# Reciprocal standard deviations: square root on ScalarE and reciprocal on VectorE in place of GpSimd's power, with four warm-up products fewer, in an attention and routed-FFN block

## Chip, cores and metric

The kernel runs on the 8 cores of one Trainium2 chip, one batch entry of 1024 tokens by 256 features on each core, with no exchange between cores. The metric is the device time in microseconds of the slowest core.

Engine names: PE is TensorE, DVE is VectorE, ACT is ScalarE, POOL is GpSimd, SP is SyncE, which here only issues transfers.

## What is computed

x has the shape (8, 1024, 256). Everything is float32.

```
xn  = (x - mean(x)) / sqrt(var(x) + 1e-5)                  over the 256 features
out = x + attention(xn) + ffn(xn)

attention: 32 heads of 8 features, linear (no softmax): a = q k^T, ctx = a v,
           group norm of ctx over each head and all tokens, then the output matrix
ffn:       x_mixed = k0 * x[s-1] + k1 * x[s] + k2 * x[s+1]  (per feature)
           h = x_mixed @ W1[p] + b1[p]                      9 paths of 64 features
           path = argmax( tanh(x_mixed @ Wo1 + bo1) @ Wo2 + bo2 )
           y = h[path] @ W2[path] + b2[path]
           z = xn + y;  (z - mean(z)) * rsqrt(var(z) + 1e-5) * gamma + beta
```

Two kinds of reciprocal standard deviations are the subject: those of the tokens x (for xn) and those of z. A third, of the heads, stays as it is.

## The kernel before

Each engine has its own hand-written list of calls; semaphores tie them together, and within an engine everything runs in the order of its list. The 1024 tokens of a core are 8 tiles of 128, taken as 4 pairs. Because the attention is linear, it is folded into one 256x256 matrix: PE builds the gram matrix of xn (`gram_tile`, L958), from it the maps, and at the end multiplies xn by the finished matrix (`attention`). The path of a token is chosen early (`router`, `scores`, `choose`, `route`, `choices`), the hidden features are masked with it (`mask`), split into a high and a low part (`hidden_high`, `hidden_low`), and multiplied by W2 (`ffn`, L921, L1041, L1042).

**The x stage.** SP and ACT each issue the transfers of four tiles of x. For each pair, DVE computes statistics per tile (`x_statistics`, L538), aggregates them to mean and variance and adds epsilon (`x_variance`, L545 and L547); POOL raises the sum to the power -1/2 (`x_pow`, L284); DVE multiplies with minus the mean (`x_offset`, L552); then ACT normalises the even tile (`normalise_even`, L362) and POOL the odd one (`normalise_odd`, L292). PE takes the tiles into the gram matrix and transposes them (`transposes`, L946), ACT copies the transposes out of PSUM (`transposed`, L368) and multiplies the centre tap (`center`, L375), and DVE adds the left and the right tap (`mix_left`, `mix_right`). `hidden` (L997) multiplies by W1. SP issues the transfer of W1 (w_sb, L264) only after tile 5 of x has landed.

**Warm-up.** Before any data is there, PE multiplies zeros sixteen times (`warm_up`, L1162, `WARM` at the top of the file); the first `gram_tile` stands behind them.

**Tables of ACT.** `load_table` (L461) runs a tanh of one column right after ACT has issued its transfers, so that the table of functions is loaded there. Tanh is used for the router; the other activations of the kernel are copies and linear maps.

**The router.** ACT's list reads `attention_high(0)` (a copy of 128x1024, L423), `router(0)` (tanh, L382), `mixed_high(0)`. `scores(0)` of PE (L1011) waits for the router's result. Later `choices(1)` (L387) copies the chosen paths of the second half for `mask`.

**The z stage.** For each pair, when `ffn` is done, DVE adds xn (`z_rows`), aggregates the moments and adds epsilon (`z_moments`, L775 and L777), subtracts the mean and multiplies by gamma in two products (L780); POOL raises to the power -1/2 (`z_pow`, L321); DVE multiplies with that and adds x (`combine`, L790) and then the attention's part (`add_attention`, L798; `add_attention_half`, L805). SP stores.

The ends of the lists of PE and DVE are:

```
attention(3, 0)                    # PE
attention(3, 1)
combine(3)                         # DVE
add_attention_half(3, 0)
add_attention_half(3, 1)
```

Of the kernel before, what the change touches and what calls it, by code (L numbers as in the profile page):

```python
# [23 lines left out]
ROW_PARTS = 65  # L24
WARM = 16

# [22 lines left out]
def block_kernel(nc, x, early, late, w1, w2, attn_w, out):  # L49
# [21 lines left out]
    with ctx:  # L71
        def sb(name, shape, dt=F32):
            return ctx.enter_context(nc.sbuf_tensor(name, shape, dt))
# [17 lines left out]
        row_bias = sb("row_bias", [ROW_PARTS, D])  # L91
        minus_half = sb("minus_half", [P, 1])
        warm = sb("warm", [P, 512], BF16)
        warm_out = sb("warm_out", [P, 1])
# [17 lines left out]
        x_mv = sb("x_mv", [P, TILES, 2])  # L112
        x_var = sb("x_var", [P, TILES])
        x_rstd = sb("x_rstd", [P, TILES])
# [23 lines left out]
        z_mv = sb("z_mv", [P, TILES, 2])  # L138
        z_var = sb("z_var", [P, TILES])
        z_rstd = sb("z_rstd", [P, TILES])  # L140
# [55 lines left out]
        def before(n):  # L196
# [9 lines left out]
        dve_done = sem("dve_done")  # L206
        (var_ready, rstd_ready, x_shift_ready, xn_even_ready, xn_odd_ready, t_ready, xnT_ready, center_ready, xm_ready,
         prep_ready) = [sem(n) for n in (
             "var_ready", "rstd_ready", "x_shift_ready", "xn_even_ready", "xn_odd_ready", "t_ready", "xnT_ready",
             "center_ready", "xm_ready", "prep_ready")]  # L210
# [7 lines left out]
             "path_rows_ready")]  # L218
        (ffn_ready, z_ready, z_var_ready, z_rstd_ready, combined, attn_ready, out_ready, xnT_hi_ready,
         xnT_lo_ready) = [sem(n) for n in (  # L220
             "ffn_ready", "z_ready", "z_var_ready", "z_rstd_ready", "combined", "attn_ready",
             "out_ready", "xnT_hi_ready", "xnT_lo_ready")]
# [15 lines left out]
        def pair(p):  # L238
            return slice(2 * p, 2 * p + 2)
# [40 lines left out]
        def _(pool):  # L280
            def x_pow(p):

                pool.wait_ge(var_ready, p + 1)
                nc.gpsimd.tensor_tensor(x_rstd[:, pair(p)], x_var[:, pair(p)], minus_half[:, :].to_broadcast([P, 2]),  # L284
                                        ALU.pow).then_inc(rstd_ready, 1)

            def normalise_odd(p):
# [30 lines left out]

            def z_pow(p):
                pool.wait_ge(z_var_ready, p + 1)  # L320
                nc.gpsimd.tensor_tensor(z_rstd[:, pair(p)], z_var[:, pair(p)], minus_half[:, :].to_broadcast([P, 2]),  # L321
                                        ALU.pow).then_inc(z_rstd_ready, 1)

            pool.dma_start(early_sb[:, :], early).then_inc(early_in, 16)
            pool.wait_ge(half_made, 1)
            x_pow(0)
            normalise_odd(0)
            x_pow(1)
            normalise_odd(1)
            x_pow(2)  # L330
            normalise_odd(2)
            x_pow(3)
            normalise_odd(3)
# [13 lines left out]
            hidden_low(7)  # L347
            z_pow(0)
            hidden_low(8)
            hidden_low(9)  # L350
            z_pow(1)
            z_pow(2)
            z_pow(3)

        @block.scalar
        def _(act):
            def normalise_even(p):

                act.wait_ge(x_shift_ready, p + 1)
                act.nop(nofuse=True)  # L360
                t = 2 * p
                nc.scalar.activation(xn[:, t, 0:D], x_sb[:, t, :], ACT.Identity, bias=x_shift[:, t:t + 1],  # L362
                                     scale=x_rstd[:, t:t + 1]).then_inc(xn_even_ready, 1)
# [94 lines left out]

            def load_table():
                act.wait_ge(half_made, 1)  # L460
                nc.scalar.activation(warm_out[:, :], minus_half[:, :], ACT.Tanh)  # L461

# [5 lines left out]

            load_inputs()
            load_table()  # L470
            normalise_even(0)
            normalise_even(1)
            transposed(0)
            center(0, 0, 1)
            center(0, 1, 1)
            normalise_even(2)
# [9 lines left out]
            center(2, 1, 2)  # L486
            attention_high(0)
            router(0)
            mixed_high(0)
# [17 lines left out]
            bias(5)  # L507
            bias(6)
            choices(1)
            hidden_high(3)  # L510
# [8 lines left out]
            turned_map()  # L519
            hidden_high(9)  # L520
            output_matrix()

        @block.vector
        def _(dve):
# [15 lines left out]
            def x_variance(p):  # L540

                dve.wait_ge(dve_done, max(after["x", 2 * p], after["x", 2 * p + 1]))
                dve.nop(nofuse=True)
                for t in (2 * p, 2 * p + 1):
                    last = nc.vector.bn_aggr(x_mv[:, t, :], x_stats[:, t, :])  # L545
                link(last)
                nc.vector.tensor_scalar(x_var[:, pair(p)], x_mv[:, pair(p), 1], EPS, None, ALU.add)\  # L547
                    .then_inc(var_ready, 1)

            def x_offset(p):  # L550
                dve.wait_ge(rstd_ready, p + 1)
                nc.vector.scalar_tensor_tensor(x_shift[:, pair(p)], x_mv[:, pair(p), 0], -1.0, x_rstd[:, pair(p)],  # L552
                                               ALU.mult, ALU.mult).then_inc(x_shift_ready, 1)
# [216 lines left out]
            def z_moments(p):  # L770

                dve.wait_ge(dve_done, after["z", p])
                dve.nop(nofuse=True)
                for t in range(2):
                    last = nc.vector.bn_aggr(z_mv[:, 2 * p + t, :], z_stats[:, 2 * p + t, :])  # L775
                link(last)
                nc.vector.tensor_scalar(z_var[:, pair(p)], z_mv[:, pair(p), 1], EPS, None, ALU.add)\  # L777
                    .then_inc(z_var_ready, 1)
                for t in range(2):
                    last = nc.vector.scalar_tensor_tensor(z[:, p % 2, t, :], z[:, p % 2, t, :],  # L780
                                                          z_mv[:, 2 * p + t, 0:1], gamma, ALU.subtract, ALU.mult)
                after["u", p] = done(last)

            def combine(p):

                dve.wait_ge(dve_done, after["u", p])
                dve.wait_ge(z_rstd_ready, p + 1)
                dve.nop(nofuse=True)
# [21 lines left out]

            def clear_edges():
                nc.vector.memset(minus_half[:, :], -0.5).then_inc(half_made, 1)
                nc.vector.memset(xn[:, :, D:D + 1], 1.0).then_inc(ones_made, 1)
                for at in (0, S + 1):
                    nc.vector.memset(xnT[:, :, at:at + 1], 0.0)
# [14 lines left out]
            x_variance(0)  # L830
            x_statistics(2)
            x_statistics(3)
            x_offset(0)
            x_variance(1)
# [472 lines left out]
```

## Time and profile before

| what | value |
|---|---|
| median of 3 runs | 78.17 us (70.65 to 78.43) |
| lowest run, the one that a span of 68.0 us fits | 70.65 us |
| profiled execution, span of its slowest core | 68.0 us (cores: 67.1 to 68.0) |
| PE matmuls busy | 63.0 us, 93% |
| DVE busy | 53.9 us, 79% |
| ACT busy | 33.0 us, 48% |
| POOL busy | 26.3 us, 39% |

The span goes from the first to the last instruction of a core; the device time is longer by what lies around it (70.65 - 68.0 = 2.65 us). Busy shares are means over the whole span and say little of a single stage; which wait ends last in a stage is read from the chain of waits and the timeline.

### The profile page before, as it was taken

Reading aid. Unit: us, or ns where it says so; the run is one execution under the profiler, and the core shown is the slowest. Engines: PE = TensorE matmul, PEld = TensorE weight load, DVE = VectorE, ACT = ScalarE, POOL = GpSimd, SP = SyncE. Lnnn points to the kernel's source line nnn. Section 1 sums busy time; section 2 is a strip of 40 time slices with the busy share of each in tenths; the row PEclk is TensorE's granted clock in tenths of the full one; section 3 lists DMA queues with packets and bytes.
Section 4 is the critical chain, followed back from the end, with each engine's and each line's share of the span. In section 5 each row is a group of like instructions: output and inputs, shape, how many; then the busy total and the mean of one; then the engine's idle time right before and its main releaser. Section 6 shows DMA issues by size and latency. Waiting matters only on the chain.

```text
span 68.0 us, 1169 instructions; the slowest of 8 cores (67.1 to 68.0 us)
## 1 busy us (share of the span) xinstructions
PE 63.0 (93%) x385; PEld 52.4 (77%) x385; DVE 53.9 (79%) x162; ACT 33.0 (48%) x58; POOL 26.3 (39%) x33
## 2 busy tenths in 40 slices
PE   3999997999999999999999999999999999999900
PEld 1333795989889864699888787999999999999800
DVE  4575775899999939947777997789967999799950
ACT  0443339999588699596990593993030000000000
POOL 3127464700000049124491089199398500500400
PEclk9999999999999999999999999999999999999999
DMA  0987389999983000000000000000000002200454
GB/s 0 269 138 206 80 229 284 283 270 278 322 257 140 0 0 10 0 0 0 0 5 0 0 0 10 0 0 0 0 0 0 0 10 87 67 5 0 154 173 136
DMA packets 3014, 5.80 MB, mean 85 GB/s; under 512 B 432, under 2 KB 2480, under 8 KB 2880
## 3 DMA queue, kind: packets, MB, share of 16 engines
q1 hardware_dynamic: 2400, 5.13, 25.7%
q10 hardware_dynamic: 576, 0.52, 2.4%
q0 software_dynamic: 32, 0.07, 1.4%
q8 instruction: 3, 0.05, 0.3%
q14 instruction: 3, 0.02, 0.1%
HBM read 4.68 MB, written 1.05 MB: 84 GB/s over the span
## 4 chain that ended last, share of the span: by engine, by line
PE 91%; DVE 2%; issue 1%; DVEq 1%
PE ps_bank L921 24%; PE ps_bank L997 13%; PE ps_bank L1162 10%; PE ps_bank L958 8%; PE ps_bank L1093 5%; PE ps_bank L978 4%; PE ps_bank L981 3%; PE ps_bank L984 3%; PE ps_bank L946 3%; PE ps_bank L928 3%; PE ps_bank L1011 2%; PE ps_bank L1041 1%; PE ps_bank L1042 1%; PE ps_bank L1109 1%; PE ps_bank L1104 1%
## 5 line engine op out<-in xcount | busy, mean ns | idle before, releaser
L306 POOL TENSOR_TENSOR hm_lo<-hm,hm_hi 128x512 fp32r<-128x512 f32 (+1 forms) x10 | 12.7, 1287 | 9.4 <-ACT hm_hi L419 9.4
L997 PE MATMUL ps_bank<-xm,w_sb 128*128 128x256 f32 x40 | 9.7, 383 | 0.0
L921 PE MATMUL ps_bank<-w_hi,hm_hi 128*128 128x256 f32 x32 | 9.5, 296 | 0.0
L921 PE MATMUL ps_bank<-w_hi,hm_lo 128*128 128x256 f32 x32 | 9.0, 281 | 0.0
L921 PE MATMUL ps_bank<-w_lo,hm_hi 128*128 128x256 f32 x32 | 9.0, 280 | 0.0
L631 DVE SCALAR_TENSOR_TENSOR hm<-chosen,late_sb,ps_bank 128x512 f32<-128x512 bf16 (+1 forms) x10 | 7.0, 741 | 1.2 <-ACT chosen L387 1.1
L997 PEld LDWEIGHTS ps_bank<-xm,w_sb 128*128 128x128 f32 x40 | 7.1, 190 | 1.0 <-DVE xm L566 0.2
L1162 PE MATMUL ps_bank<-warm 128*128 128x512 bf16 x16 | 6.5, 596 | 1.2 <-DVE warm L809 1.2
L311 POOL TENSOR_TENSOR w_lo<-w_sb,w_hi 128x256 fp32r<-128x256 f32 x4 | 2.8, 727 | 11.6 <-ACT w_last L407 11.6
L321 POOL TENSOR_TENSOR z_rstd<-z_var,minus_half 128x2 f32<-128x2 f32 x4 | 3.4, 858 | 9.8 <-DVE z_var L777 9.8
L394 ACT ACTIVATE ps_bank<-ps_bank,early_sb 128x512 f32<-128x512 f32 (+1 forms) x10 | 6.2, 654 | 1.2 <-PE ps_bank L984 1.2
L921 PEld LDWEIGHTS ps_bank<-w_hi,hm_hi 128*128 128x128 f32 x32 | 6.0, 188 | 0.4 <-POOL hm_lo L306 0.3
L921 PEld LDWEIGHTS ps_bank<-w_lo,hm_hi 128*128 128x128 f32 x32 | 6.0, 189 | 0.1
L958 PE MATMUL ps_bank<-xn 128*128 128x257 f32 (+1 forms) x32 | 6.1, 327 | 0.0
L1162 PEld LDWEIGHTS ps_bank<-warm 128*128 128x128 bf16 x16 | 2.2, 142 | 5.0 <-issue 3.8
L921 PEld LDWEIGHTS ps_bank<-w_hi,hm_lo 128*128 128x128 f32 x32 | 6.0, 188 | 0.0
L419 ACT ACTIVATE hm_hi<-hm 128x512 fp32r<-128x512 f32 (+1 forms) x10 | 5.9, 624 | 0.0
L958 PEld LDWEIGHTS ps_bank<-xn 128*128 128x128 f32 x32 | 5.4, 190 | 0.6
L921 PE MATMUL ps_bank<-attn_hi,xnT_hi 128*128 128x256 f32 x16 | 4.5, 282 | 0.0
L921 PE MATMUL ps_bank<-attn_lo,xnT_hi 128*128 128x256 f32 x16 | 4.4, 278 | 0.0
L921 PE MATMUL ps_bank<-attn_hi,xnT_lo 128*128 128x256 f32 x16 | 4.4, 277 | 0.0
L558 DVE SCALAR_TENSOR_TENSOR xm<-xnT,early_sb,xm 128x256 f32<-128x256 f32 (+1 forms) x6 | 3.5, 603 | 0.8 <-ACT xm L375 0.8
(141 smaller groups left out, 145.4 us busy)
## 6 DMA issues: line engine op xcount, KB each, us to landing
w_sb<-w SPq DMA_DIRECT2D x2, 640.0 KB, 9.0
attn_w_sb<-attn_w SPq DMA_DIRECT2D x1, 1280.0 KB, 9.6
late_sb<-late SPq DMA_DIRECT2D x1, 896.0 KB, 11.8
out<-x_sb SPq DMA_DIRECT2D x3, 256.0 KB, 2.4
x_sb<-x ACTq DMA_DIRECT2D x4, 128.0 KB, 4.8
x_sb<-x SPq DMA_DIRECT2D x4, 128.0 KB, 4.2
out<-x_sb SPq DMA_DIRECT2D x2, 128.0 KB, 1.8
early_sb<-early POOLq DMA_DIRECT2D x1, 73.0 KB, 4.7
```

Of the source, the lines that this page charges most:

```text
L306: nc.gpsimd.tensor_tensor(hm_lo[g][0:r, j, :], hm[0:r, j, :], hm_hi[g][0:r, j, :].bitcast(F32), ALU.subtract).then_inc(hm_lo_ready, 1)
L311: nc.gpsimd.tensor_tensor(w2_lo[:, j, :], w2_sb[:, j, :], w2_hi[:, j, :].bitcast(F32), ALU.subtract).then_inc(w2_lo_ready, 1)
L321: nc.gpsimd.tensor_tensor(z_rstd[:, pair(p)], z_var[:, pair(p)], minus_half[:, :].to_broadcast([P, 2]), ALU.pow).then_inc(z_rstd_ready, 1)
L394: nc.scalar.activation(ps_h[m][0:r, :], ps_h[m][0:r, :], ACT.Identity, bias=b1_col[0:r, j:j + 1]).then_inc(biased, 1)
L419: nc.scalar.activation(hm_hi[g][0:r, j, :], hm[0:r, j, :], ACT.Copy).then_inc(hm_hi_ready, 1)
L558: after["left", p, c] = done(nc.vector.scalar_tensor_tensor(xm[:, c, PT * p:PT * (p + n)], xnT[:, c, PT * p:PT * (p + n)], tap[:, 0, c:c + 1],
L631: nc.vector.scalar_tensor_tensor(hm[0:r, j, :], chosen[0:r, g, :], feature_rank[0:r, j:j + 1], ps_h[m][0:r, :], ALU.is_equal, ALU.mult).th ...
L921: last = mm(ps, a, r, start=(i == 0 and not started), stop=(i == len(todo) - 1 and ended))
L958: last = mm(ps_gram[:, at:at + n], xn[:, t, chunk(c)], xn[:, t, P * c:D + 1], start=(t == 1 and c == 0), stop=(t == TILES - 1 and c == DC ...
L997: last = mm(ps_h[n][:, toks], w1_sb[:, c, chunk(j)], xm[:, c, GT * g + PT * first:GT * g + PT * (first + pairs)], start=(c == 0), stop=(c ...
L1093: last = mm(ps_gram_qv[m][:, :], gram[:, c, chunk(m)], wqkvT.rearrange("p c (a n) -> p c a n", n=D)[:, c, 0:3:2, :], start=(c == 0), stop= ...
L1162: mm(ps_warm[:, :], warm[:, 0:P], warm[:, :], start=True, stop=True)
```

## The change

- `x_pow` and `z_pow` of POOL are gone. DVE no longer adds epsilon: ACT computes sqrt(variance + epsilon) with epsilon as its bias operand (`x_root`, `z_root`), and DVE takes the reciprocal ahead of `x_offset` and at the end of `z_moments`.
- In DVE's list `x_offset(0)` moves ahead of `x_statistics(3)`.
- ACT's table at the start is the one with the square root; a table with tanh is loaded ahead of `router(0)`, and the one with the square root again ahead of `choices(1)`, after `router(1)`.
- `WARM` is 12 instead of 16.

```diff
-WARM = 16
+WARM = 12
...
         @block.gpsimd
-            x_pow(0)
             normalise_odd(0)
-            x_pow(1)
             normalise_odd(1)
...
-            z_pow(0)
             hidden_low(8)
             hidden_low(9)
-            z_pow(1)
...
         @block.scalar
+            def x_root(p):
+
+                act.wait_ge(var_ready, p + 1)
+                nc.scalar.activation(x_std[:, pair(p)], x_mv[:, pair(p), 1], ACT.Sqrt, bias=eps_col[:, :])\
+                    .then_inc(std_ready, 1)
+
+            def z_root(p):
+
+                act.wait_ge(z_var_ready, p + 1)
+                nc.scalar.activation(z_std[:, pair(p)], z_mv[:, pair(p), 1], ACT.Sqrt, bias=eps_col[:, :])\
+                    .then_inc(z_std_ready, 1)
...
-            def load_table():
+            def load_roots():
                 act.wait_ge(half_made, 1)
+                nc.scalar.activation(warm_out[:, :], minus_half[:, :], ACT.Sqrt, scale=-1.0)
+
+            def load_tanh():
                 nc.scalar.activation(warm_out[:, :], minus_half[:, :], ACT.Tanh)
...
             load_inputs()
-            load_table()
+            load_roots()
+            x_root(0)
             normalise_even(0)
+            x_root(1)
             normalise_even(1)
+            x_root(2)
             transposed(0)
             center(0, 0, 1)
+            x_root(3)
             center(0, 1, 1)
...
             attention_high(0)
+            load_tanh()
             router(0)
...
+            load_roots()
             choices(1)
...
             hidden_high(9)
+            z_root(0)
             output_matrix()
+            z_root(1)
+            z_root(2)
+            z_root(3)
...
         @block.vector
             def x_variance(p):
...
-                link(last)
-                nc.vector.tensor_scalar(x_var[:, pair(p)], x_mv[:, pair(p), 1], EPS, None, ALU.add)\
-                    .then_inc(var_ready, 1)
+                last.then_inc(var_ready, 1)
 
             def x_offset(p):
-                dve.wait_ge(rstd_ready, p + 1)
+                dve.wait_ge(std_ready, p + 1)
+                link(nc.vector.reciprocal(x_rstd[:, pair(p)], x_std[:, pair(p)]))
...
             def z_moments(p):
...
-                link(last)
-                nc.vector.tensor_scalar(z_var[:, pair(p)], z_mv[:, pair(p), 1], EPS, None, ALU.add)\
-                    .then_inc(z_var_ready, 1)
+                last.then_inc(z_var_ready, 1)
+                dve.wait_ge(z_var_ready, p + 1)
...
                 after["u", p] = done(last)
+                dve.wait_ge(z_std_ready, p + 1)
+                after["rstd", p] = done(nc.vector.reciprocal(z_rstd[:, pair(p)], z_std[:, pair(p)]))
...
             x_statistics(2)
+            x_offset(0)
             x_statistics(3)
-            x_offset(0)
             x_variance(1)
             x_offset(1)
```

How the lists stand is shown at two places, each as rows of one engine's program: line, operation, written tile, read tiles and the written shape.

ACT from its first table load to the copy of the second pair's transposes, before (xnT are the transposes, xm the centre product):

```order
L461 ACT_TABLE_LOAD
L461 ACTIVATE warm_out<-minus_half 128x1
L362 ACTIVATE xn<-x_sb,x_shift,x_rstd 128x256 x2
L368 ACTIVATE xnT<-ps_bank 128x2x256
L375 ACTIVATE xm<-xnT,early_sb 128x256 x2
L362 ACTIVATE xn<-x_sb,x_shift,x_rstd 128x256
L368 ACTIVATE xnT<-ps_bank 128x2x256
```

The same stretch of ACT after the change:

```order
L455 ACT_TABLE_LOAD
L455 ACTIVATE warm_out<-minus_half 128x1
L342 ACTIVATE x_std<-x_mv,eps_col 128x2
L356 ACTIVATE xn<-x_sb,x_shift,x_rstd 128x256
L342 ACTIVATE x_std<-x_mv,eps_col 128x2
L356 ACTIVATE xn<-x_sb,x_shift,x_rstd 128x256
L342 ACTIVATE x_std<-x_mv,eps_col 128x2
L362 ACTIVATE xnT<-ps_bank 128x2x256
L369 ACTIVATE xm<-xnT,early_sb 128x256
L342 ACTIVATE x_std<-x_mv,eps_col 128x2
L369 ACTIVATE xm<-xnT,early_sb 128x256
L356 ACTIVATE xn<-x_sb,x_shift,x_rstd 128x256
```

Four roots have come in; the third stands ahead of the copy of the first transposes, the fourth between the two centre products of the first pair.

ACT around the router of the first half, before (xnT_hi is `attention_high`, router_h the router's tanh):

```order
L375 ACTIVATE xm<-xnT,early_sb 128x512 x2
L423 ACTIVATE xnT_hi<-xnT 128x2x512
L382 ACTIVATE router_h<-ps_bank,early_sb 64x512
L411 ACTIVATE xm_hi<-xm 128x512
L434 ACTIVATE sum_rows<-ps_bank 128x256
```

And after:

```order
L369 ACTIVATE xm<-xnT,early_sb 128x512 x2
L417 ACTIVATE xnT_hi<-xnT 128x2x512
L458 ACT_TABLE_LOAD
L458 ACTIVATE warm_out<-minus_half 128x1
L376 ACTIVATE router_h<-ps_bank,early_sb 64x512
L405 ACTIVATE xm_hi<-xm 128x512
L428 ACTIVATE sum_rows<-ps_bank 128x256
```

A table load and a small activation now stand between the two; the rest of the order is the same.

## Rows read from the trace of the kernel before

**Rows 1.** Cores: span from first to last instruction, mean granted clock.

```profile
core 0: 68.0 us, clock 1.000
...
core 7: 68.0 us, clock 0.996
```

**Rows 2.** Chain of waits, core 0, in order of time: start us, length us, what.

```profile
1.18 6.58 PE ps_bank L1162 x16
7.76 1.31 PE ps_bank L958 x8
...
20.02 0.83 PE ps_bank L1011 x8
...
64.10 0.88 DVE x_sb L790 x2
```

**Rows 3.** Timeline, core 0, start: start us, length us, engine, line, operation, [idle before <-releaser].

```profile
2.63 1.28 ACT L461 ACT_TABLE_LOAD   x1 [2.63 <-issue]
...
3.93 0.20 ACT L461 ACTIVATE warm_out<-minus_half 128x1 f32<-128x1 f32 x1
...
4.92 0.17 DVE L547 TENSOR_SCALAR x_var<-x_mv 128x2 f32<-128x2 f32 x1
...
5.25 0.71 POOL L284 TENSOR_TENSOR x_rstd<-x_var,minus_half 128x2 f32<-128x2 f32 x1 [3.29 <-DVE x_var L547]
...
5.99 0.16 DVE L552 SCALAR_TENSOR_TENSOR x_shift<-x_mv,x_rstd 128x2 f32<-128x2 f32 x1 [0.25 <-POOL x_rstd L284]
...
6.34 0.56 POOL L292 TENSOR_SCALAR xn<-x_sb,x_rstd,x_shift 128x256 f32<-128x256 f32 x1 [0.38 <-DVE x_shift L552]
...
7.13 0.14 PEld L1162 LDWEIGHTS ps_bank<-warm 128*128 128x128 bf16 x1 [0.28 <-issue]
...
7.60 1.48 PE L958 MATMUL ps_bank<-xn 128*128 128x257 f32 x8
```

**Rows 4.** Timeline, core 0, 7.7 to 13.6 us.

```profile
7.73 0.33 SPq L264 DMA_DIRECT2D w_sb<-w  x1
...
9.55 0.60 ACT L368 ACTIVATE xnT<-ps_bank 128x512 f32<-128x512 f32 x1 [1.09 <-PE ps_bank L946]
...
11.06 0.59 ACT L362 ACTIVATE xn<-x_sb,x_shift,x_rstd 128x256 f32<-128x256 f32 x1
...
11.74 0.63 PE L946 MATMUL ps_bank<-early_sb,xn 128*128 128x128 f32 x4 [0.48 <-issue]
...
13.52 1.08 PE L997 MATMUL ps_bank<-xm,w_sb 128*128 128x256 f32 x4
```

**Rows 5.** Timeline, core 7, the first x_shift.

```profile
5.54 0.71 POOL L284 TENSOR_TENSOR x_rstd<-x_var,minus_half 128x2 f32<-128x2 f32 x1 [3.58 <-DVE x_var L547]
5.78 0.76 DVE L538 BATCH_NORM_STATS2 x_stats<-x_sb 128x6 f32<-128x256 f32 x2 [0.39 <-DMA x_sb<-x]
6.45 0.14 DVE L552 SCALAR_TENSOR_TENSOR x_shift<-x_mv,x_rstd 128x2 f32<-128x2 f32 x1
```

**Rows 6.** Tile w_sb, core 0: issue to landing of its transfers (w1 the shortest).

```profile
DMA to landing us min/median/max: 4.9/9.0/13.0
```

**Rows 7.** Timeline, core 0, 17 to 20.9 us.

```profile
17.00 1.05 ACT L423 ACTIVATE xnT_hi<-xnT 128x1024 fp32r<-128x1024 f32 x1
...
19.04 0.68 ACT L382 ACTIVATE router_h<-ps_bank,early_sb 64x512 f32<-64x512 f32 x1 [0.98 <-PE ps_bank L997]
...
19.86 0.99 PE L1011 MATMUL ps_bank<-late_sb,router_h 128*128 128x9 f32 x8
```

**Rows 8.** Timeline, core 0, ACT ahead of choices(1).

```profile
34.65 1.22 ACT L394 ACTIVATE ps_bank<-ps_bank,early_sb 64x512 f32<-64x512 f32 x2
...
38.22 0.60 ACT L387 ACTIVATE chosen<-ps_bank 128x512 bf16<-128x512 f32 x1 [2.34 <-PE ps_bank L1019]
```

**Rows 9.** Timeline, core 0, DVE at the end.

```profile
59.58 0.88 DVE L790 SCALAR_TENSOR_TENSOR x_sb<-z,z_rstd,x_sb 128x256 f32<-128x256 f32 x2 [0.24 <-POOL z_rstd L321]
...
65.00 0.76 DVE L805 TENSOR_TENSOR x_sb<-ps_bank,x_sb 128x256 f32<-128x256 f32 x2
```

More of the change, by code:

```diff
@@ L92, in block_kernel @@
         minus_half = sb("minus_half", [P, 1])
+        eps_col = sb("eps_col", [P, 1])
         warm = sb("warm", [P, 512], BF16)
@@ L112, in block_kernel @@
         x_mv = sb("x_mv", [P, TILES, 2])
-        x_var = sb("x_var", [P, TILES])
+        x_std = sb("x_std", [P, TILES])
         x_rstd = sb("x_rstd", [P, TILES])
@@ L138, in block_kernel @@
         z_mv = sb("z_mv", [P, TILES, 2])
-        z_var = sb("z_var", [P, TILES])
+        z_std = sb("z_std", [P, TILES])
         z_rstd = sb("z_rstd", [P, TILES])
@@ L206, in block_kernel @@
         dve_done = sem("dve_done")
-        (var_ready, rstd_ready, x_shift_ready, xn_even_ready, xn_odd_ready, t_ready, xnT_ready, center_ready, xm_ready,
+        (var_ready, std_ready, x_shift_ready, xn_even_ready, xn_odd_ready, t_ready, xnT_ready, center_ready, xm_ready,
          prep_ready) = [sem(n) for n in (
-             "var_ready", "rstd_ready", "x_shift_ready", "xn_even_ready", "xn_odd_ready", "t_ready", "xnT_ready",
+             "var_ready", "std_ready", "x_shift_ready", "xn_even_ready", "xn_odd_ready", "t_ready", "xnT_ready",
              "center_ready", "xm_ready", "prep_ready")]
@@ L218, in block_kernel @@
              "path_rows_ready")]
-        (ffn_ready, z_ready, z_var_ready, z_rstd_ready, combined, attn_ready, out_ready, xnT_hi_ready,
+        (ffn_ready, z_ready, z_var_ready, z_std_ready, combined, attn_ready, out_ready, xnT_hi_ready,
          xnT_lo_ready) = [sem(n) for n in (
-             "ffn_ready", "z_ready", "z_var_ready", "z_rstd_ready", "combined", "attn_ready",
+             "ffn_ready", "z_ready", "z_var_ready", "z_std_ready", "combined", "attn_ready",
              "out_ready", "xnT_hi_ready", "xnT_lo_ready")]
@@ L280, in _ @@
         def _(pool):
[L281 to L285, printed above, removed]
             def normalise_odd(p):
@@ L317, in head_pow @@
                                         ALU.pow).then_inc(head_rstd_ready, 1)
[L319 to L322, printed above, removed]
             pool.dma_start(early_sb[:, :], early).then_inc(early_in, 16)
             pool.wait_ge(half_made, 1)
-            x_pow(0)
             normalise_odd(0)
-            x_pow(1)
             normalise_odd(1)
-            x_pow(2)
             normalise_odd(2)
-            x_pow(3)
             normalise_odd(3)
@@ L347, in _ @@
             hidden_low(7)
-            z_pow(0)
             hidden_low(8)
             hidden_low(9)
-            z_pow(1)
-            z_pow(2)
-            z_pow(3)
         @block.scalar
         def _(act):
+            def x_root(p):
[6 more added lines that the diff above has]
+                    .then_inc(z_std_ready, 1)
             def normalise_even(p):
@@ L782, in z_moments @@
                 after["u", p] = done(last)
+                dve.wait_ge(z_std_ready, p + 1)
+                after["rstd", p] = done(nc.vector.reciprocal(z_rstd[:, pair(p)], z_std[:, pair(p)]))
             def combine(p):
-                dve.wait_ge(dve_done, after["u", p])
-                dve.wait_ge(z_rstd_ready, p + 1)
+                dve.wait_ge(dve_done, after["rstd", p])
                 dve.nop(nofuse=True)
@@ L811, in clear_edges @@
             def clear_edges():
+                nc.vector.memset(eps_col[:, :], EPS)
                 nc.vector.memset(minus_half[:, :], -0.5).then_inc(half_made, 1)
```

## Prediction

> **What bounds the kernel now.** I read the spans of the cores first: 68.0 us on cores 0 and 7, with a granted clock of 1.000 and 0.996 [rows 1]. Of the three runs only the one of 70.65 us fits such a span, so I take it as the profiled execution's own time: 68.0 us and 2.65 us around it. The median, 78.17 us, is 7.5 us above it; my sum and forecast are for an execution like the profiled one.
>
> Second, the chain of waits on core 0. It is PE almost without a break from 1.18 us to about 64; it begins with the sixteen warm-up products (6.58 us) and the eight gram products of the first two tiles (1.31 us from 7.76), and only at 64.10 does it pass to DVE, which ends it with the last two combinations [rows 2]. The reader is to see two things: warm-ups are on the chain only as far as real work is ready behind them, and any wait of PE between 12 and 64 us goes to the end in full.
>
> Third, the timeline of the start. DVE has the first pair's moments at 4.9 us (x_var starts at 4.92), GpSimd's power runs 5.25 to 5.96, x_shift starts at 5.99, GpSimd's xn ends at 6.90, and PE, which is still in its warm-ups, takes it at 7.60 [rows 3]. Fourth, the next link: ScalarE copies the first transposes at 9.55, the third pair's xn starts behind them at 11.06, and PE has stood idle 0.48 us when it takes that at 11.74 [rows 4]. So the true bound of the x stage is ScalarE's queue, not GpSimd. Last, the place where PE takes the router's result, and the end of DVE's work.
>
> **The change, part by part.**
>
> *Chain of a pair.* Before, from moments to x_shift: 5.99 - 4.90 = 1.1 us. Now: hand-over to ScalarE 0.1 (as from x_shift's end at 6.15 to the next work there), the root, hand-over 0.05, reciprocal, link 0.03, x_shift. The root of 128x2 is in no row: from below the 128x1 activation of 0.20 [rows 3], from above the 128x256 one of 0.59 [rows 4]; I take 0.25, being nearest to the small one. The reciprocal: from below 0.16 like x_shift, from above 0.48, a 128x256 operation of this engine (half of 0.88 and its overlap) [rows 2]; I take 0.16. Sum 0.59, so 0.5 us is saved; at the upper ends 1.25, so 0.15 lost. x_offset(0) also goes ahead of the statistics of tile 3, but stays behind those of tile 2. On core 7 these come late: their data ended the wait at 5.78, and x_shift came only at 6.45 [rows 5]. There the early root is worth hardly 0.1.
>
> *Warm-ups.* On core 0 the last of their weight loads is at 7.13, fourteen products after the start at 1.18: one per 0.43 us. Twelve at that pace end near 6.3 us. xn is ready at 6.90 - 0.51 = 6.4, PE begins at 6.5, not 7.60. The pace rises on this core only about 7.15 (the last two products take the rest, to 7.76), and the gram's 1.31 us are at the fast pace; so 0.65 us of gram work is done at half pace: 0.33 done, 0.98 left, end near 8.25 against 9.07. The granted clock reads 1.00 all along, so the pace, not that reading, is what I go by. Transposes and hand-over take 0.48 (9.07 to 9.55): ScalarE could copy at 8.75, a gain of 0.8.
>
> *ScalarE's queue in the x stage.* It now holds four roots. x_root(2) stands ahead of that copy and needs tile 5, which landed at 7.7 (the transfer of w1, which waits for it, is issued at 7.73 [rows 4]). Statistics 0.4, moments 0.35, hand-over and root 0.35: 8.8 to 8.9. So the copy starts at 8.9, not 9.55: 0.65 gained. x_root(3) stands between the two centre products: 0.2 of the queue's time (0.25 less a little overlap), on the path to xn of pair 2, where PE waited. Net on core 0: 0.65 - 0.2 = 0.45 gained, and all later work of PE, ScalarE and DVE moves with it. PE then wants w1 at 13.52 - 0.45 = 13.07; it lands 4.9 us after 7.73, at 12.6 [rows 4, 6]: no wait. On core 7: 0.07 gained and 0.2 lost, so 0.13 later.
>
> *Table of tanh.* load_tanh stands between attention_high(0) and router(0). ScalarE ends attention_high(0) at 18.05 and waits 0.98 us for PE; router(0) runs 19.04 to 19.72, and PE takes it at 19.86 for the scores, which are on the chain at 20.02 [rows 2, 7]. Now behind attention_high: the load 1.28, the small activation 0.20, router(0) 0.68, hand-over 0.1 and some 0.0 to 0.1 of gaps less overlap: 2.25 us, while PE comes for the scores 19.86 - 18.05 = 1.81 us after. Both ends move together with the head, so the wait is 0.4 us whatever was gained ahead. Nothing later gives it back, as PE's chain has no gap. Queued behind the load are also xm_hi and the token row; they come 0.4 late beside a PE that is 0.4 late.
> The Trainium skill, "ScalarE: Activation LUTs", What ACT_TABLE_LOAD costs, gives 1283 ns for the load, as the row here, and about 1380 ns of drain with it, 2.66 us for a switch. The row here shows no drain, but ahead of it the engine had run nothing. With the drain the wait would be some 1.4 us longer.
>
> *Roots again.* load_roots stands ahead of choices(1): ScalarE is free from 35.87 and waits 2.34 us for PE until 38.22 [rows 8]. 1.28 + 0.20 fit with 0.8 to spare: no cost.
>
> *z.* Per pair DVE loses the addition of epsilon (0.17 as x_var in [rows 3], of which I count half, as its neighbours overlap it) and gets a reciprocal (0.16): 0.08 more. For pair 2 the 0.24 us wait for GpSimd's power goes instead [rows 9]: 0.1 less. ScalarE is idle there, and its root (0.35 with hand-overs) is covered by the two products that stand between, 128x256 as the two that take 0.88 [rows 2]. DVE ends the chain, so three pairs count: 0.08 - 0.1 + 0.08, about 0.05 more. GpSimd's hm_lo comes earlier by one power, which nobody waits for.
>
> *Sum.* Core 0: 68.0 - 0.45 + 0.4 + 0.05 = 68.0. Core 7: 68.0 + 0.13 + 0.4 + 0.05 = 68.6. The slowest core sets the time and landings differ by core and execution, so I take the middle, 68.3; with 2.65 that is 70.95, and I say 71.0.
>
> **Rivals.**
> A, the switch of tables costs more in mid-stream. Its place is load_tanh, its price a second 1.28 (as if the engine lost the load's own length once more, the only length a row has), and it decides as soon as PE's wait for router(0) passes 1.4 us. The second switch, 2.57 + 0.20 from 35.87, would end at 38.64, 0.42 past 38.22. 71.0 + 1.28 + 0.42 = 72.7, slower by 2.9%. For it: a load behind running work is in no row. Against: the one load there is starts the moment that the queue is free, and is followed in 0.02 us. The page's drain would give 72.8 in the same way.
> B, the head's gain stands: the load overlaps the tail of attention_high or PE meets router(0) without a wait. 70.65 - 0.45 + 0.05 = 70.25. Against it is plain addition, 2.25 against 1.81.
> C, with twelve warm-ups PE stays at its slow pace through gram and transposes. Work of 1.31 + 0.45 twice, 3.5 us, takes 7 from 6.5: the second transposes end at 13.5, not about 11.3, and the kernel ends 2.2 later, 72.9. For it: PE has four products less of work behind it when the gram begins, and where data come late it now stands idle longer before. Against: on core 0 the gap is only 0.2 us, from 6.3 to 6.5.
> D, the whole of the shorter start goes through: PE starts 1.1 us earlier (7.60 to 6.5), and the 0.45 of ScalarE's stage comes off behind it, with the load hidden: 70.65 - 1.1 - 0.45 = 69.1. ScalarE's roots behind tile 5 speak against it.
>
> **How the numbers follow.** Forecast 0.56; A 0.13, B 0.17, C 0.06, D 0.08. A measurement of this kernel can tell about 2%, 1.4 us, from no change. Slower by that: most of A and C, 0.17; faster: D, 0.08; the rest, 0.75, within. The range takes in B and most of A's lower part (a part of the second length): 70.0 to 72.3.
>
> **What would show it.** Right: x_shift of pair 0 about 0.5 us earlier; gram at 6.5 on core 0; x_root(2) ending just ahead of the first copy; a table load right behind attention_high(0), and PE idle about 0.4 us before the scores with ScalarE as releaser; the first hidden products earlier than 13.52 on core 0, the scores at about the same time as before; no wait at choices(1). Wrong: a gap beside the load of more than 0.2 us, scores more than 0.3 us earlier than 19.86, the eight gram products of the second pair of tiles taking over 2 us, or a root over 0.4 us.

## The result and the profile after

The changed kernel takes 72.29 us (median of 4 runs, 71.99 to 73.56), the kernel before 74.41 us in the same runs (4 runs, 70.28 to 78.43). Leaving out the executions in which cores ran at a lower granted clock (78.17 and 78.43 of before, 73.56 of after), as every ratio in this text does, the ratio is 1.026, with an interval of 1.021 to 1.032: slower, by about 1.8 us. Forecast were 71.0 us (against 70.65) and no measurable change. The profiled execution took 72.19 us.

Cores (answers to [rows 1], where the slowest had 68.0 us):

```profile
core 0: 69.6 us, clock 0.998
...
core 5: 70.4 us, clock 1.000
...
core 7: 69.1 us, clock 0.998
```

The fastest core is now slower than the slowest of before, at the same clock. So the loss is in the program of every core, not in one late transfer. The chain of waits of core 5, its two pauses of PE with what follows them (start, length, what):

```profile
20.23 0.34 issue
20.57 1.03 PE ps_bank L1018 x8
...
52.23 1.49 issue
53.72 0.95 PE ps_bank L928 x6
```

The reader is to see that PE stands still twice. The first pause, before the scores, is the one that the prediction gave 0.4 us. The second, 1.49 us ahead of the first `attention` products, is in no part of it, and it is there on all eight cores with 1.46 to 1.49 us. `attention` needs attn_lo of DVE. The timeline of DVE shows why that is late, and POOL's shows what runs beside it (both core 5; start, length, engine, line, operation):

```profile
47.74 0.40 DVE L759 TENSOR_TENSOR attn_row<-ps_bank,row_bias 65x256 f32<-65x256 f32 x1
48.18 3.13 DVE L760 CAST row_parts<-attn_row 65x256 fp32r<-65x256 f32 x1
51.35 0.41 DVE L761 TENSOR_TENSOR row_parts<-attn_row,row_parts 1x256 fp32r<-1x256 f32 x1
51.79 0.25 DVE L781 BATCH_NORM_AGGREGATE z_mv<-z_stats 128x2 f32<-128x6 f32 x2
52.08 0.88 DVE L785 SCALAR_TENSOR_TENSOR z<-z,z_mv,late_sb 128x256 f32<-128x256 f32 x2
52.87 0.16 DVE L789 RECIPROCAL z_rstd<-z_std 128x2 f32<-128x2 f32 x1
52.95 0.67 DVE L753 TENSOR_TENSOR attn_lo<-ps_bank,attn_hi 128x512 fp32r<-128x512 f32 x1
...
44.92 6.24 POOL L301 TENSOR_TENSOR hm_lo<-hm,hm_hi 64x512 fp32r<-64x512 f32 x5 [1.40 <-ACT hm_hi L413]
```

The same place in the kernel before (core 0):

```profile
47.47 0.66 DVE L754 CAST row_parts<-attn_row 65x256 fp32r<-65x256 f32 x1
...
48.97 0.87 DVE L780 SCALAR_TENSOR_TENSOR z<-z,z_mv,late_sb 128x256 f32<-128x256 f32 x2
...
44.19 3.79 POOL L306 TENSOR_TENSOR hm_lo<-hm,hm_hi 64x512 fp32r<-64x512 f32 x3 [1.40 <-ACT hm_hi L419]
49.14 0.86 POOL L321 TENSOR_TENSOR z_rstd<-z_var,minus_half 128x2 f32<-128x2 f32 x1 [1.16 <-DVE z_var L777]
49.97 2.54 POOL L306 TENSOR_TENSOR hm_lo<-hm,hm_hi 128x512 fp32r<-128x512 f32 x2
```

One small conversion of DVE (65x256, `tensor_copy` in the row of the map) takes 3.13 us instead of 0.66. Look at its end: 51.31, and GpSimd's block of subtractions ends at 51.16, 0.15 earlier. Before, it ended at 48.13 and the block of three at 47.98, again 0.15. So in both kernels the conversion is over 0.15 us after GpSimd stops, whenever it began. What changed is how long GpSimd goes on. The removed z_pow(0) stood between the third and the fourth subtraction; it waited 1.16 us for z_var and ran 0.86 us, and in that window DVE ended the conversion and did the small subtraction, the moments and most of the products of z. Now GpSimd does five subtractions without a break.

The head, core 0 (answers to [rows 3, 4]):

```profile
4.42 0.30 ACT L342 ACTIVATE x_std<-x_mv,eps_col 128x2 f32<-128x2 f32 x1 [0.31 <-DVE x_mv L552]
...
4.75 0.17 DVE L557 RECIPROCAL x_rstd<-x_std 128x2 f32<-128x2 f32 x1
4.95 0.16 DVE L558 SCALAR_TENSOR_TENSOR x_shift<-x_mv,x_rstd 128x2 f32<-128x2 f32 x1
...
5.91 1.58 PE L965 MATMUL ps_bank<-xn 128*128 128x257 f32 x8 [0.38 <-POOL xn L287]
...
8.63 0.29 ACT L342 ACTIVATE x_std<-x_mv,eps_col 128x2 f32<-128x2 f32 x1 [1.41 <-DVE x_mv L552]
8.83 0.58 ACT L362 ACTIVATE xnT<-ps_bank 128x512 f32<-128x512 f32 x1
...
11.19 0.63 PE L953 MATMUL ps_bank<-early_sb,xn 128*128 128x128 f32 x4 [1.52 <-ACT xn L356]
```

The copy of the first transposes starts at 8.83 (9.55 before; 8.9 was predicted), just behind the third root, and PE has the third pair at 11.19 (11.74 before, [rows 4]). ScalarE around the router, core 5, and PE's scores (answers to [rows 7]), then the second load (to [rows 8]):

```profile
17.21 1.05 ACT L417 ACTIVATE xnT_hi<-xnT 128x1024 fp32r<-128x1024 f32 x1
18.28 1.28 ACT L458 ACT_TABLE_LOAD   x1
19.57 0.20 ACT L458 ACTIVATE warm_out<-minus_half 128x1 f32<-128x1 f32 x1
19.79 0.68 ACT L376 ACTIVATE router_h<-ps_bank,early_sb 64x512 f32<-64x512 f32 x1
...
20.57 1.03 PE L1018 MATMUL ps_bank<-late_sb,router_h 128*128 128x9 f32 x8 [0.34 <-issue]
...
36.65 1.28 ACT L455 ACT_TABLE_LOAD   x1
...
38.95 0.60 ACT L381 ACTIVATE chosen<-ps_bank 128x512 bf16<-128x512 f32 x1 [0.81 <-PE ps_bank L1026]
```

Both loads run at 1.28 us directly behind the work ahead of them. The second ends with 0.8 us to spare, as predicted.

And the kernel before at the place of the second pause, core 0, first in the chain of waits and then in the timeline:

```profile
51.47 0.75 PE ps_bank L921 x6
```

```profile
51.19 0.28 PE L1042 MATMUL ps_bank<-w_last,hm_lo 128*128 128x256 f32 x1
...
51.31 0.34 PE L921 MATMUL ps_bank<-attn_hi,xnT_hi 128*128 128x256 f32 x1
```

The spans (core 5, 70.4, against core 0 of before, 68.0) can now be taken apart. The scores start at 20.57 against 20.02 [rows 2]: 0.55 later, 0.34 of it the pause and the rest this core's later head. From there to `attention(0, 0)` it is 33.15 against 31.45 us: 1.70 more, of which 1.49 is the pause and 0.20 the scores, which are 1.03 long on the chain after a pause and 0.83 [rows 2] without one. The first six products of `attention` are also 0.20 longer, 0.95 against 0.75. So each pause costs its length and 0.2 more. The timeline shows where most of the 0.2 comes from: the chain counts a row from the end of the one before it, and without a pause the first product overlaps that one. The scores start at 19.86 in the timeline [rows 7] and at 20.02 on the chain, `attention` at 51.31 and at 51.47, so 0.16 us of overlap is lost with a pause. 0.55 + 1.70 + 0.20 is 2.45, against 2.4 in the spans.

These two spans are of two single cores, and their heads differ by when x landed. From the end of the scores to the end of the span the cores of one kernel agree within some 0.1 us, and this stretch is the finer measure: 47.12 to 47.21 us on the eight cores before, 48.70 to 48.81 after. So 1.59 us of the loss (the difference of the means, 48.75 and 47.16) stands behind the scores, on every core.

### The profile page after: what moved, and what is told of

It is laid out like the page before. It is cut to its first block, busy times and chain, and to the rows that moved or that the text cites. A ratio compares the mean times of both kernels' runs of the same rounds, so it can differ in the third digit from the quotient of the medians.

```text
span 70.4 us, 1165 instructions; the slowest of 8 cores (69.1 to 70.4 us)
## 1 busy us (share of the span) xinstructions
PE 62.5 (89%) x381; PEld 52.1 (74%) x381; DVE 56.3 (80%) x163; ACT 38.0 (54%) x70; POOL 20.6 (29%) x25
## 4 chain that ended last, share of the span: by engine, by line
PE 72%; DMA 17%; issue 3%; DVE 1%; ACTq 1%; DVEq 1%
PE ps_bank L928 24%; PE ps_bank L1004 13%; DMA x_sb<-x 9%; DMA w_sb<-w 8%; PE ps_bank L1100 5%; PE ps_bank L985 4%; PE ps_bank L988 3%; PE ps_bank L991 3%; PE ps_bank L1018 3%; PE ps_bank L935 2%; PE ps_bank L965 2%; PE ps_bank L1048 1%; PE ps_bank L1049 1%; PE ps_bank L1116 1%; PE ps_bank L1111 1%
## 5 line engine op out<-in xcount | busy, mean ns | idle before, releaser
L348 ACT ACTIVATE z_std<-z_mv,eps_col 128x2 f32<-128x2 f32 x4 | 1.2, 295 | 16.2 <-DVE z_mv L781 16.2
L1169 PE MATMUL ps_bank<-warm 128*128 128x512 bf16 x12 | 5.3, 632 | 1.2 <-DVE warm L815 1.2
L287 POOL TENSOR_SCALAR xn<-x_sb,x_rstd,x_shift 128x256 f32<-128x256 f32 x4 | 2.5, 626 | 8.4 <-DVE x_shift L558 8.4
L1169 PEld LDWEIGHTS ps_bank<-warm 128*128 128x128 bf16 x12 | 1.6, 144 | 3.9 <-issue 2.8
```

What stands on the lines that cost most here:

```text
L287: nc.gpsimd.tensor_scalar(xn[:, t, 0:D], x_sb[:, t, :], x_rstd[:, t:t + 1], x_shift[:, t:t + 1], ALU.mult, ALU.add).then_inc(xn_odd_ready, 1)
L1169: mm(ps_warm[:, :], warm[:, 0:P], warm[:, :], start=True, stop=True)
```

## The experiments

The theory, from the timelines above: **(1)** operations of DVE that convert, or take two inputs out of SBUF, are held while GpSimd's subtractions (two inputs out of SBUF) run back to back, and z_pow(0) was what kept GpSimd away. Rivals: **(2)** the new chain of root and reciprocal of z, which stands ahead of attn_lo in DVE's list, makes attn_lo late, and the long conversion is only how the record shows it, **(3)** the place is innocent, and the loss comes from the warm-ups, the table loads or the x part. All kernels compute the full output. The kernel before is at 70.03 to 70.10 us in all these runs, and not at the 70.28 and 70.65 that it took beside the changed kernel; so kernels are compared by their ratios to it.

**GpSimd waits for the moments.** Starting from the changed kernel:

```diff
 # GpSimd
+            pool.wait_ge(z_var_ready, 1)
             hidden_low(8)
             hidden_low(9)
```

> The changed kernel with one wait more: GpSimd waits for the moments of z's first pair ahead of hidden_low(8), where the power had made it wait before; no power is computed. Theory 1 (the conversion of row_parts on VectorE is held for as long as GpSimd runs its hm_lo subtractions back to back; the removed power had opened that row of subtractions): the conversion takes 0.7 us, not 3.1, PE's gap ahead of attention(0,0) goes from 1.5 to under 0.1 us, the time falls by 1.4 to 1.5 us to 70.7 to 70.9. Theory 2 (the new chain of root and reciprocal of z, which stands ahead of attn_lo in VectorE's list, makes attn_lo late, and the long conversion is only how the record shows it): the chain is untouched here, so the gap stays at 1.5 us and the time at 72.2. Theory 3 (the tables of ScalarE): no effect, 72.2.

Measured: 71.51, 72.25, 73.20 and 73.21 us; ratio 1.026 (1.018 to 1.033), from the first two, so no gain that is clear of noise. The other two have a core that fell to a slow pace at the head (shown under *Warm-ups alone*). DVE and POOL on core 0:

```profile
49.48 0.64 DVE L761 CAST row_parts<-attn_row 65x256 fp32r<-65x256 f32 x1
...
50.89 1.60 DVE L786 SCALAR_TENSOR_TENSOR z<-z,z_mv,late_sb 128x256 f32<-128x256 f32 x1
...
50.93 2.71 POOL L301 TENSOR_TENSOR hm_lo<-hm,hm_hi 128x512 fp32r<-128x512 f32 x2 [0.96 <-DVE z_mv L782]
```

The conversion is back to 0.64, but the two products of z, released by the same moments as the two subtractions, now take 3.04 us together instead of 0.88 (the first alone 1.60), and PE pauses 1.15 us. The hold moved to the next operations with two SBUF inputs. Pause and time missed the expectation, which looked at the conversion only: the wait was too short. That the conversion shrank with root and reciprocal untouched speaks for theory 1; the pause that stays leaves theory 2 open here.

**Another form of the conversion.** In the changed kernel:

```diff
-                link(nc.vector.tensor_copy(row_parts[:, :], attn_row[:, :]))
+                link(nc.vector.tensor_tensor(row_parts[:, :], attn_row[:, :], attn_row[:, :], ALU.max))
```

> The changed kernel with the conversion of row_parts written as an operation with two inputs (the maximum of attn_row with itself), same sizes, same place. Theory 1 in its narrow form (only the copy's form is held by GpSimd): it takes about 0.4 us, as the addition of the same 65x256 ahead of it, and PE's gap goes. Theory 1 in a wider form (whatever takes both inputs from SBUF is held too): it takes about 3 us and the gap stays at 1.5. Theory 2: the gap stays whatever it takes.

Measured in one execution: 72.11 us. Core 2:

```profile
48.06 3.25 DVE L760 TENSOR_TENSOR row_parts<-attn_row 65x256 fp32r<-65x256 f32 x1
```

It is held as the copy was: a form with two SBUF inputs does not escape.

**ScalarE converts.** In the changed kernel:

```diff
 # VectorE
-                link(nc.vector.tensor_copy(row_parts[:, :], attn_row[:, :]))
+                dve.wait_ge(row_cast, 1)
 # ScalarE, behind hidden_high(9)
+                act.wait_ge(row_summed, 1)
+                nc.scalar.activation(row_parts[:, :], attn_row[:, :], ACT.Copy).then_inc(row_cast, 1)
```

> The changed kernel with the conversion of row_parts on ScalarE, which is idle there; GpSimd runs through as in the changed kernel. Theory 1: 0.4 to 0.5 us on ScalarE and two hand-overs, the row is ready by 49.2 instead of 51.8, PE's gap goes, 70.7 to 70.9 us; perhaps a little better than with the wait of GpSimd. Theory 2: gap and 72.2 us stay.

Measured: 71.47 us, ratio 1.020 (1.016 to 1.024). ScalarE does it in 0.42 us, and then (core 6):

```profile
48.17 2.81 DVE L768 TENSOR_TENSOR row_parts<-attn_row,row_parts 1x256 fp32r<-1x256 f32 x1 [0.49 <-ACT row_parts L463]
```

A subtraction on a single partition, 0.41 or 0.42 us in every other run, takes the hold over. PE pauses 1.17 us. Moving one operation away does not help as long as the next one is of the same kind.

**The kernel before, with its power late.** Nothing of the change is in this one:

```diff
-            z_pow(0)
             hidden_low(8)
             hidden_low(9)
+            z_pow(0)
```

> The kernel before with one line moved: z_pow(0) of GpSimd behind hidden_low(9), so that the five subtractions of the second half run back to back, and nothing else of the change. Theory 1: the conversion takes 3 us or more here too, PE's gap of about 1.5 us opens ahead of attention(0,0), the time goes from 70.3 to about 71.8. Theories 2 and 3: 70.3 as before, as root, reciprocal and table loads are absent.

Measured: 71.52 to 72.01 us, and once 78.28; ratio 1.023 (1.018 to 1.028). Core 5:

```profile
47.82 3.19 DVE L754 CAST row_parts<-attn_row 65x256 fp32r<-65x256 f32 x1
...
44.60 6.26 POOL L306 TENSOR_TENSOR hm_lo<-hm,hm_hi 64x512 fp32r<-64x512 f32 x5 [1.43 <-ACT hm_hi L419]
```

The order of GpSimd's queue alone brings nearly the whole loss, with the power, sixteen warm-ups and one table load all in place. PE pauses 1.55 to 1.61 us ahead of `attention` on the eight cores. There is no root and no reciprocal in this kernel: theories 2 and 3 both fall.

**GpSimd waits for the products of z.** The changed kernel, with a wait for two products of z's first pair (the count of DVE's finished operations is 39 there):

```diff
+            pool.wait_ge(dve_done, 39)
             hidden_low(8)
             hidden_low(9)
```

> The changed kernel, with GpSimd waiting ahead of hidden_low(8) until VectorE has done the two products of z's first pair (not only its moments). Theory 1 in its wide form (any VectorE operation that takes both inputs from SBUF, or converts, is held while GpSimd's subtractions run back to back): neither the conversion (0.7 us) nor the products (0.9 us) are held, PE's gap ahead of attention(0,0) is under 0.1 us, 70.7 to 70.9 us. Theory 2 (the root and the reciprocal ahead of attn_lo cost PE by themselves): a gap of 0.3 us or more stays.

Measured: 70.17 us (10 runs), ratio 1.001 (0.998 to 1.004). Core 2:

```profile
47.89 0.67 DVE L761 CAST row_parts<-attn_row 65x256 fp32r<-65x256 f32 x1
...
49.32 0.88 DVE L786 SCALAR_TENSOR_TENSOR z<-z,z_mv,late_sb 128x256 f32<-128x256 f32 x2
...
50.28 2.54 POOL L301 TENSOR_TENSOR hm_lo<-hm,hm_hi 128x512 fp32r<-128x512 f32 x2 [1.87 <-DVE z_rstd L790]
```

One wait, 1.87 us long on an engine that has time, takes away the whole loss behind the scores: no pause of PE is left at `attention`, and from the end of the scores to the end of the span it is 46.98 to 47.12 us, where the changed kernel has 48.70 to 48.81. The pause of 0.34 us before the scores stays. The time came out 0.5 to 0.7 us better than expected. The expectation counted the pause of 1.49 us, but not the 0.20 behind it, and some 0.4 of the rest is that the kernel before itself was that much quicker in these runs; by the ratios, 1.026 to 1.001, the wait gains 1.8 us. The subtractions end at 52.82, later than before (52.51), and nobody waits for them.

**The parts of the change alone**, from the kernel before. First the x part with its tables of root and tanh, sixteen warm-ups, z by the power:

> The kernel before with the x part alone: roots on ScalarE and reciprocals on VectorE for the tokens, the load of tanh's table ahead of router(0); z still by GpSimd's power, sixteen warm-ups. The prediction's sum: 0.34 us of PE waiting for the router, 0 to 0.5 us gained ahead of it, so 70.1 to 70.5 us, 0 to 0.5% over before. If the table costs more in mid-stream than its 1.28 us: over 71.

Measured: 70.48 us (9 runs), ratio 1.006 (1.004 to 1.008), with the pause of 0.34 us before the scores. Then the z part alone, x by the power, sixteen warm-ups:

```diff
 # GpSimd
-            z_pow(0)
             hidden_low(8)
             hidden_low(9)
-            z_pow(1)
...
```

> The kernel before with the z part alone: roots on ScalarE, reciprocals on VectorE, the root's table loaded ahead of choices(1); x by GpSimd's power, sixteen warm-ups. Theory 1: nothing holds GpSimd between hidden_low(7) and (8), so the conversion takes 3 us, the gap of 1.5 us opens, 71.5 to 71.9 us, as with the moved line alone. If the z part has a cost of its own, more than that.

Measured: 71.71 us, ratio 1.024 (1.020 to 1.028): a conversion of 3.10 us, five subtractions in 6.24, PE's pause 1.46.

**The z part with the wait** for the products, x by the power, sixteen warm-ups:

> The z part alone with the same wait of GpSimd; x by power, sixteen warm-ups. Theory 1: what the z part cost (1.7 us) goes in full, 69.9 to 70.2 us. If root and reciprocal cost VectorE at the end, 0.05 to 0.1 over before.

Measured: 69.88 us (10 runs, 69.62 to 70.25), ratio 0.997 (0.994 to 1.000). It is the best version that was run, 0.2 us under the kernel before, with an interval that just stays below 1. The chain passes both places without a pause. From the end of the scores to the end of the span it is 46.98 to 47.11 us, 0.1 less than before (47.12 to 47.21): what the z part gains where nothing is held.

**Warm-ups alone**, from the kernel before, `WARM = 12`, and in another kernel `WARM = 8`:

> The kernel before with twelve warm-up products, nothing else. If warm-ups only hold PE up where xn is ready earlier: on core 0 of the profile this was 0.6 us, but what follows (ScalarE's queue) is 0.48 us behind, so 0 to 0.5 us faster, within the interval of no change. If PE's pace stays low with fewer of them: gram products of the first tiles take 2.6 us, not 1.3, and the time is 1 us or more longer.

> The kernel before with eight warm-up products: the suspected cause of the slow gram doubled. PE then stands idle 3 us or more ahead of the gram on most cores. If that gap decides, the gram's products are at the slow pace on several cores in nearly every execution: no time under 71.2 us, most 71.3 to 72. If the slow executions have another cause: 69.9 to 70.2 as with sixteen.

Measured with twelve: ten executions from 69.87 to 78.04; one is at 78.04, six lie between 71.3 and 72.8 and three between 69.8 and 70.4 (the ratio of 1.000, 0.997 to 1.003, is of these three). With eight: 71.92 us, all four between 71.77 and 72.13, ratio 1.026 (1.021 to 1.031). PE's first gram on two cores of the one with twelve:

```profile
7.57 2.75 PE L958 MATMUL ps_bank<-xn 128*128 128x257 f32 x8 [2.05 <-POOL xn L292]
...
6.59 1.58 PE L958 MATMUL ps_bank<-xn 128*128 128x257 f32 x8 [0.96 <-POOL xn L292]
```

and on two cores of the one with eight:

```profile
6.78 1.58 PE L958 MATMUL ps_bank<-xn 128*128 128x257 f32 x8 [2.00 <-POOL xn L292]
...
7.22 2.94 PE L958 MATMUL ps_bank<-xn 128*128 128x257 f32 x8 [2.45 <-POOL xn L292]
```

With twelve, the granted clock of core 0 is 0.56 in the stretch from 7.5 to 10 us, half pace being the 1.2 GHz level; its span is 69.7 us beside 67.2 to 67.9 of the other cores. With eight, PE stands idle for 1.66 to 2.47 us on the eight cores (3 us or more had been expected): the gram takes 2.94 on four of them, 1.80 to 2.20 on three and 1.58 on one. The three are slow too, only later: their second gram takes 2.15 to 2.56 us instead of 1.48 (core 3):

```profile
9.77 2.32 PE L958 MATMUL ps_bank<-xn 128*128 128x257 f32 x8
```

Their granted clock reads 0.50 to 0.54 from 8 to 10 us. On the four with 2.94 it reads 1.00 while the products take twice their time, so on them the pace shows in the lengths alone. Long idleness behind few warm-ups brings the slow stretch, but the gap alone does not decide: the core with 1.66 us is among the slow ones, and the one with 2.00 is not. With twelve, gaps up to 1.43 us left the gram at 1.58 in this execution. One slow core is enough, since the slowest sets the time. The same stands in the changed kernel with the short wait, in the execution of 73.21 us, on core 0 (span 71.4 us, the others 69.2 to 69.8; granted clock 0.51 from 7.2 to 9 us):

```profile
7.21 2.94 PE L966 MATMUL ps_bank<-xn 128*128 128x257 f32 x8 [1.97 <-POOL xn L287]
```

**The router's pause.** The kernel with the wait, with one piece of ScalarE's and one of DVE's work on W1 moved back:

```diff
 # ScalarE
             w1_high(1)
-            w1_high(2)
...
             hidden_high(0)
+            w1_high(2)
 # VectorE
             w1_low(1)
-            w1_low(2)
...
             mask(4)
+            w1_low(2)
```

> The changed kernel with GpSimd's wait for the two products of z's first pair, and the third part of W1's high and low copies (0.62 us of ScalarE, 0.68 of VectorE) moved from ahead of the router to where hidden_split needs them; twelve warm-ups. If PE's wait for the router comes from ScalarE's queue alone, the table load then ends 0.5 us earlier against PE, the wait of 0.34 us at the scores is gone, and the time is 69.6 to 69.8, 0.3 to 0.6% under before. If something else of the change costs at that place, 70.0 stays.

Measured: 70.36 us (12 runs), ratio 1.004 (1.002 to 1.007): a miss. PE's pause before the scores is still 0.34 us. ScalarE, freed of one copy, only waits 0.59 us for PE's transposes instead; the load stands behind attention_high(0), and that stands behind PE. The subtraction on DVE, in its new place, delays what follows it. DVE and POOL on core 4, and the chain of waits there:

```profile
35.46 1.62 DVE L645 TENSOR_TENSOR w_lo<-w_sb,w_hi 128x512 fp32r<-128x512 f32 x1
...
33.90 2.64 POOL L301 TENSOR_TENSOR hm_lo<-hm,hm_hi 128x512 fp32r<-128x512 f32 x2 [1.83 <-ACT hm_hi L414]
```

```profile
38.33 0.20 DVE choice L605
...
38.58 0.40 PE ps_bank L1027 x4
```

PE takes the choices only when this row of DVE is done, on all eight cores. And the row is late by the same mechanism: the moved subtraction has two inputs in SBUF, it began inside the second of two subtractions of GpSimd, and it took 1.62 us, where the same 128x512 operation takes 0.68 in its old place. From the end of the scores to the end of the span this kernel is 0.27 us slower than the one without the move (mean of eight cores, 47.32 against 47.05).

**The same with sixteen warm-ups.**

> The ninth kernel with sixteen warm-ups. If fewer warm-ups gain nothing where data come late, but let PE fall to its slow pace in some executions (a core at a mean granted clock of 0.976, the gram's eight products in 2.7 us, 1.5 us longer), then the lowest times are those of the ninth kernel within 0.2 us, and executions of 71 us and more are fewer. If the four products fewer are worth something, this one is 0.3 us or more slower.

Measured: 70.55 us (13 runs), ratio 1.007 (1.005 to 1.009). Beside the last, twelve warm-ups are worth 0.2 us in the median, which the two intervals do not separate from nothing; of the twelve executions with twelve warm-ups two took 71.91 and 72.30, and with sixteen none is between 70.8 and 78.

## Why the prediction failed

The step that failed is one sentence under *z*: "GpSimd's hm_lo comes earlier by one power, which nobody waits for." Nobody waits for hm_lo, that is right. But the power's wait and its run were also a stretch in which GpSimd left DVE alone. Without them the subtractions join into a block of 6.24 us, a conversion that takes 0.66 lasts 3.13, and through z's products and attn_lo the delay reaches PE's list as 1.49 us. Shown by the power moved (before alone, ratio 1.023) and by the wait put back (the changed kernel, from 1.026 to 1.001). The row that would have hinted at it stood in the trace of before: the same conversion took 0.66 us there, began 0.51 us ahead of the end of GpSimd's block and ended 0.15 after it. No run shows it alone; a conversion of 65x128 with GpSimd idle took 0.22, so an estimate for 65x256 is 0.2 to 0.4 us. The prediction asked of the removed power only who waits for its result.

The Trainium skill, "SBUF — State Buffer", Who interferes with whom, has the rule for such holds: a DVE instruction with two SBUF inputs contends with a GpSimd instruction that reads SBUF, copies and casts can do so too, and "whoever issues first gets the shared pair for the whole instruction". The traces agree on which operations are held (the cast, the maximum, the 1x256 subtraction, the products) and which are not (attn_row from PSUM and SBUF, 0.40; the statistics, 0.75). On the length they differ: one subtraction of 64x512 or 128x512 takes 1.25 us, and the conversion that began inside the third was held through the fourth and fifth as well.

The other steps:

- *Chain of a pair.* 0.59 us from moments to x_shift was predicted; the last moments of core 0 end at 4.39 and x_shift starts at 4.95, so 0.56. x_shift is 1.04 us earlier than before, not 0.5: the other half is luck, as x landed earlier in this execution and the first statistics start at 3.27 instead of 3.69. Right in the step, with 0.30 for the root (taken 0.25) and 0.17 for the reciprocal (0.16).
- *Warm-ups and ScalarE's queue.* On core 0 the warm-ups end at 5.52, not 6.3, and the gram runs at 5.91 and takes 1.58, not at 6.5 with a part at half pace; their pace differs by core (sixteen take 4.98 to 6.58 us before). That made no difference, as the copy at 8.83 waits for the roots (8.9 predicted), x_root(3) takes 0.2 of the queue's time, and attention_high(0) is 0.6 us earlier (0.45 predicted). One sum there is off by 0.12: 6.5 + 0.65 + 0.98 is 8.13, not 8.25. But on average over the cores attention_high(0) starts at 16.60 instead of 16.67: five gain 0.1 to 0.9 and three lose 0.6 to 0.9 (landings of x differ by core and execution), and the slowest sets the time. The middle of two cores was not enough for that, and the gain is nearly nil.
- *Table of tanh.* 0.4 predicted, 0.34 measured, and 0.20 more on the chain behind the pause, mostly lost overlap, which the sum lacked. The x part alone costs 0.43 us. Rival B falls with it, and D.
- *Rival A.* No second length anywhere: the load starts 0.02 us after the work ahead of it ends and is followed 0.01 to 0.02 us later. The Trainium skill, "ScalarE: Activation LUTs", What ACT_TABLE_LOAD costs, would add about 1380 ns of drain; the rows show none in mid-stream.
- *Rival C.* Not in the profiled execution, but real in others: core 0 of the run with the short wait has it in the rows, at a mean clock of 0.976, and with eight warm-ups every execution is slower. The execution of 73.56 us has two cores at 0.976 too; no trace of it was kept, so that it is the same is likely and not shown. The rival was priced as if it came in every execution or in none (2.2 us, chance 0.06); it comes in some, at 1.3 us or more.
- *z.* Reciprocal 0.16, and the combination of pair 2 stands 0.1 behind its reciprocal and no longer waits for GpSimd [rows 9]. The size was off: 0.05 us more was predicted for the tail, and with nothing held it came out 0.1 less.

The time lies in the range of 70.0 to 72.3, at its very end and by luck, for a reason that the text did not have. By the experiments the ratio is made up so: 1.006 for the x part times 1.024 for the z part is 1.030, against 1.026 (1.021 to 1.032) measured. The warm-ups alone are 1.000; nothing beyond that is needed to close the sum.

## What to carry to other kernels

Before removing an operation from GpSimd, look not only at who waits for its result but at what the engine does in the time that is freed, and which operations of VectorE (conversions, two inputs out of SBUF) run beside it; a small operation whose row is longer than its like, ending just after GpSimd stops, may mark such a place. The same holds for moving an operation: one that was free of a hold in its old place can fall into one in the new. A wait on the engine that has time (here 1.87 us on GpSimd) can be the cheapest repair. Judge warm-ups over many executions and by the slowest core, not by one profile.

## What the runs showed of the hardware

- A held VectorE operation can be held through several GpSimd instructions, when these follow one another without a break: 3.13 us for a 65x256 conversion, 2.81 for a 1x256 subtraction. In the run with the short wait, though, the first product of z came through after the first of two subtractions (1.60 us). Which of the two happens, and why, was not settled. A third case stands in the run with W1 moved: a 128x512 subtraction that began inside the last of two took 1.62 us instead of 0.68.
- GpSimd's power of 128x2 beside z's products held nobody: they took 0.87 us for two, as without it. The power itself took 0.86 there and 0.71 at the head [rows 3], so it may be the one that waited; this was not tested.
- Twelve warm-ups followed by 2.05 or 1.97 us of idleness left PE at half pace for the gram (2.75 and 2.94 us, granted clock 0.56 and 0.51), with 0.96 us it kept its full pace (1.58); with eight warm-ups, 2.45 us of idleness gave 2.94, and 2.00 gave 1.58 on one core. With eight, the granted clock read 1.00 on the cores with 2.94.
- After a pause of 0.34 or of 1.49 us alike, PE's next products on the chain took 0.20 us more, at a granted clock of 1.00: 0.16 is the overlap with the product before, which a pause takes away, and 0.04 is length (0.99 to 1.03 for the scores).
